# Third stage of a two-layer graph network: four accumulating squares on ScalarE in place of one square and VectorE's row sum

## What was changed

In the third stage ScalarE squares the 4 tiles of a chunk in four instructions of 64 columns, each of which also adds up its squares into one column of `t_var`. VectorE's sum over the squares is gone, and `t_root` waits for the squares' semaphore. Before it writes `t_var` for a chunk, `t_sq_` now waits until `t_rec` of the chunk two before is done.

```diff
             def t_sq_(c):
-                wait(act, t_var_sb, count(c - 2))
-                square(t_sq[:, c % 2], bank_t(c)[:, 0:TC * H], t_o_ps, t_sq_sb, c)
+
+                wait(act, t_rstd_sb, count(c - 2))
+                act.wait_ge(t_o_ps, count(c))
+                for t in range(TC):
+                    last = A(t_sq[:, c % 2, t * H:(t + 1) * H], bank_t(c)[:, t * H:(t + 1) * H], ACT.Square,
+                             accum_out=t_var[:, c % 2, t:t + 1])
+                last.then_inc(t_sq_sb, 1)
 
             def t_root(c):
-                std(t_std[:, c % 2], t_var[:, c % 2], t_var_sb, t_std_sb, c)
+                std(t_std[:, c % 2], t_var[:, c % 2], t_sq_sb, t_std_sb, c)
...
-
-            def t_var_(c):
-                variance(t_var[:, c % 2], t_sq[:, c % 2], t_sq_sb, t_var_sb, c)
...
                 dense(g_rec, node_step(m - 3))
-                edge(t_var_, c - 2)
                 dense(g_scale, node_step(m - 3))
```

## The program it belongs to

```python
def _L0_gnn_ref(node_features, edge_index, edge_features, ...):
    msg_in = jnp.concatenate([h_dst, h_src, edge_features], axis=1)
    messages = relu(msg_in @ W_m1 + b_m1) @ W_m2 + b_m2
    aggregated = segment_sum(messages, dst_idx, N)
    upd_in = jnp.concatenate([node_features, aggregated], axis=1)
    updated = relu(upd_in @ W_u1 + b_u1) @ W_u2 + b_u2
    return _layer_norm(node_features + updated, gamma, beta)

def _L1_gnn_ref(x, src, dst, W_self1, W_neigh1, b1, W_self2, W_neigh2, b2):
    def sage_conv(h, W_s, W_n, b):
        agg = segment_sum(h[src], dst, N) * inv_deg
        return h @ W_s + agg @ W_n + b
    return sage_conv(relu(sage_conv(x, W_self1, W_neigh1, b1)), W_self2, W_neigh2, b2)

x = _layernorm(x + _L0_gnn_ref(x, edge_index, edge_attr_16, ...))
x = _layernorm(x + _L1_gnn_ref(x, src, dst, ...))
```

## The kernel as it stood

| | before |
|---|---|
| time, median of 3 runs | 1366.35 us (1365.27 to 1366.46) |
| the profiled execution: time | 1367.17 us |
| the profiled execution: span | 1365.5 us |
| mean granted clock of TensorE | 0.979 |
| TensorE matmul (PE) busy | 1299.3 us, 95% |
| VectorE (DVE) busy | 1077.9 us, 79% |
| ScalarE (ACT) busy | 899.3 us, 66% |
| GpSimd (POOL) busy | 966.1 us, 71% |

### One profiled run, no edit

One profiled execution on the slowest core, in us unless ns is written; L12 is line 12 of the kernel. 1 busy time (PEld: TensorE's weight loads), 2 busy tenths in 40 slices (PEclk: granted clock), 3 DMA queues, 4 the chain that ended last, 5 costly groups with the idle time before them and its releaser, 6 DMA issues.

```text
span 1365.5 us, 27335 instructions
## 1 busy us (share of the span) xinstructions
PE 1299.3 (95%) x9228; PEld 1085.4 (79%) x9228; DVE 1077.9 (79%) x2108; ACT 899.3 (66%) x1815; POOL 966.1 (71%) x992
## 2 busy tenths in 40 slices
PE   4899999999999999799999999999999999999991
PEld 3677777778877777688988997888888888888880
DVE  4677777777777777588777776999999988888882
ACT  2366666666666666465666666777777777777771
POOL 6777777777777770567777762777777777777775
PEclk9799999999999999899999999999999999999996
DMA  5244444444444442367777774866676633333321
GB/s 154 71 105 103 105 116 119 113 105 113 106 101 103 118 129 62 100 171 198 185 206 203 188 188 124 197 175 180 174 179 174 179 87 95 100 97 101 97 87 41
DMA packets 298663, 179.18 MB, mean 131 GB/s; under 512 B 233379, under 2 KB 237805, under 8 KB 298503
## 3 DMA queue, kind: packets, MB, share of 16 engines
q1 hardware_dynamic: 265703, 144.78, 38.6%
q0 software_dynamic: 31424, 30.95, 9.9%
q10 hardware_dynamic: 1396, 1.68, 0.3%
HBM read 120.32 MB, written 60.01 MB: 132 GB/s over the span
## 4 chain that ended last, share of the span: by engine, by line
PE 91%; DVE 4%; ACT 1%; issue 1%; POOL 1%; DMA 1%; SPq 0%; DVEq 0%; ACTq 0%
PE psF L759 15%; PE psM L759 11%; PE psE L759 10%; PE psM L752 7%; PE psG L801 5%; PE psG L759 5%; PE psF L752 5%; PE psF L775 5%; PE psM L824 3%; PE psM L826 3%; PE psM L833 3%; PE psE L853 3%; PE psM L834 3%; PE psG L752 3%; PE psE L897 2%; PE psM L897 1%
## 5 line engine op out<-in xcount | busy, mean ns | idle before, releaser
L629 POOL DMA_INDIRECT er<-in_x,edges x376 | 361.7, 962 | 117.5 <-issue 112.5
L629 POOL DMA_INDIRECT er<-x_rows,rows x196 | 191.8, 979 | 112.7 <-issue 56.4
L629 POOL DMA_INDIRECT er<-h_rows,rows x196 | 194.4, 992 | 88.1 <-issue 59.4
L711 POOL DMA_INDIRECT out_rows<-held,edges x196 | 200.1, 1021 | 59.7 <-issue 59.4
L1445 DVE TENSOR_TENSOR_SCAN psM<-same,psM 64x512 f32<-64x512 f32 x98 | 125.0, 1275 | 12.0 <-ACT late L1017 6.1
L759 PE MATMUL psM<-bd_c,held 128*128 128x128 f32 x784 | 126.2, 277 | 0.1
L759 PE MATMUL psF<-bd_u,f_U 128*128 128x128 f32 x632 | 123.6, 278 | 0.8 <-ACT f_U L1029 0.8
L759 PE MATMUL psF<-bd_c,f_xT 128*128 128x128 f32 x632 | 123.2, 277 | 0.0
L1387 DVE TENSOR_REDUCE n_var<-held 128x8 f32<-128x512 f32 x98 | 66.1, 676 | 61.5 <-ACT held L1033 61.3
L759 PEld LDWEIGHTS psM<-bd_c,held 128*128 128x128 f32 x784 | 107.1, 192 | 8.9 <-DVE held L1399 4.1
L1037 ACT ACTIVATE f_std<-f_var,eps_c 128x8 f32<-128x8 f32 x196 | 58.0, 296 | 76.2 <-DVE f_var L1387 71.9
(11 more groups left out here) (231 smaller groups left out, 3631.2 us busy)
## 6 DMA issues: line engine op xcount, KB each, us to landing
xd<-in_x SPq DMA_DIRECT2D x98, 256.0 KB
out_rows<-g_out SPq DMA_DIRECT2D x98, 256.0 KB, 2.1
held<-src_line SPq DMA_DIRECT2D x49, 256.0 KB, 3.7
x_rows<-held SPq DMA_DIRECT2D x98, 128.0 KB
same<-same_line SPq DMA_DIRECT2D x98, 128.0 KB
inv<-inv_line SPq DMA_DIRECT2D x98, 128.0 KB
h_rows<-late SPq DMA_DIRECT2D x98, 128.0 KB
same<-same_line SPq DMA_DIRECT2D x49, 130.0 KB
```

What stands on the lines that cost most here:

```text
L629: pool.indirect_dma_start(into, None, table, bass.IndirectOffsetOnAxis(index, 0)).then_inc(s, 16)
L711: pool.indirect_dma_start(out, bass.IndirectOffsetOnAxis(edges[:, SIDX, t:t + 1], 0), held[:, t * H:(t + 1) * H], None, bounds_check=bound ...
```

## Timing with the edit

The edit hardly moved the run time (+0.16%).

| | before | after |
|---|---|---|
| time, median of 16 runs | 1366.49 us (1365.27 to 1369.32) | 1369.06 us (1367.26 to 1370.84) |
| profiled execution: time | 1367.17 us | 1369.85 us |
| profiled execution: span | 1365.5 us | 1368.2 us |
| busy, VectorE / ScalarE / GpSimd | 1077.9 / 899.3 / 966.1 us | 1067.3 / 912.9 / 962.5 us |
| first to last t_std (third stage) | 862.1 to 1111.8 us | 862.8 to 1120.6 us |

The ratio is 1.0016 with a 95% interval of 1.0009 to 1.0023: 0.16% or 2.6 us slower, a tenth of the 27 us that were forecast. The third stage grew by 257.8 - 249.7 = 8.1 us, and 2.7 us of that reached the end.

A forecast was written before the change was run, and what follows sets the result against it. The prediction took TensorE to set the pace in the third stage; 1.6 - 0.5 = 1.1 us more a step over 24.5 steps gave 1366 + 27 = 1393 us, 8 times in 10 between 1368 and 1420.

The forecast's parts named there:

- the 27 us that were forecast: Third stage: 1.1 us more a step over 24.5 steps, 27 us added to 1366 us; slower had chance 0.84.
- the stated range: Whole kernel's time: 8 times in 10 between 1368 and 1420 us.
- the 1.1 us: Third-stage step: 1.6 us of new ScalarE work less 0.5 us of slack, so 1.1 us more a step.
- the passing on: From the third stage to the kernel's end: all 27 us of the stage's growth were added to 1366 us.
- the bound of the whole: Between 861.8 and 1111.1 us: TensorE sets the pace, busy 60.00 of 60.00 us, chain of waits only its matmuls.
- ScalarE's new work: ScalarE, third stage: eight squares of 64 columns at 0.28 us each, 2.24 instead of 0.60, 1.6 us more a step.
- The slack in the loop: ScalarE's third-stage loop from f_sq_a to the next: its only slack was f_sq_a's wait for TensorE, about 0.5 us.
- VectorE's saving: VectorE, third stage: two sums of 0.38 us a step removed, outside the loop, no gain expected; faster had chance 0.03.
- The way it could stay the same: Third stage: squares overlap, sums store free, 0.96 us a pair, 0.4 us inside 0.5 us slack; 1366 us, chance 0.13.

The follow-up runs named there:

- those with the copy: Kernel before and changed kernel, each with VectorE's product g_out = g_r * g_rstd replaced by a reduction that only copies g_r: 1361.70 us and 1368.24 us.

## Looking back

### Why the prediction was wrong

**The main cause of the outcome.** The kernel ends with four scatters by which GpSimd writes the last chunk of edge rows. They wait for two things: that GpSimd is through with its scatters before them, and that the dense stream (the rows without edges) has stored its last result, g_out. The later of the two sets the time, and the change lengthened the dense stream, which had 6.2 us to spare. The last chunk's scatters can start 3.49 us after the last g_out begins (3.48 or 3.49 us in all five runs in which GpSimd waited there), which in the kernel before is 1341.84 + 3.49 = 1345.33 us; GpSimd reached them at 1351.54 us by its own unbroken stream. The change made the third stage 8.1 us longer and moved the last g_out to 1349.80 us, that way to 1353.29 us. GpSimd reached the same scatters at 1354.22 us: 2.7 us later than before, and that is the measured loss. With half of the scatters left out, so that the dense stream alone set the end, the same change cost 5.6 us; with GpSimd's long scatters taken away, 7.2 us.

**Which steps failed.** The forecast of 27 us was 1.1 us a step in the third stage, for 24.5 steps, passed on whole to the end. The larger failure is in the 1.1 us: the stage grew by 8.1 us, 0.34 us a step, so 19 us of the miss lie there. The other is the passing on: of the 8.1 us, 2.7 arrived. That 1369.06 us still lies inside the stated range, which began at 1368 us, is the width of the range and not the merit of its sum.

**What bounds the kernel.** The prediction took TensorE for the bound of the whole, as it was busy 60.00 of 60.00 us in the stage and filled 91% of the chain of waits, and passed each us of the stage on to the end. This transfer failed. TensorE was full in the stage, but the kernel ended with 1.29 us a scatter on GpSimd, and the last matmul stood at 1338 us in a span of 1365.5 us. A chain is followed back from one end; it does not say how near the second way is. Leaving out half of the scatters took 6.0 us off the kernel before.

**The size of ScalarE's new work.** This term was mis-sized most. The prediction estimated 0.28 us for an accumulating square of 64 columns. It measured 0.20 us, as its two instructions, the square and the read of the accumulator, each start 0.10 us after the one ahead. The eight took 1.58 us in place of 2.24, so 0.98 us was added a step and not 1.6: this term was too large by two thirds. In the stage the change cost 8.1 / 24 = 0.34 us a step and not 1.1.

**The slack in the loop.** The prediction took the loop through ScalarE's f_sq_a for the one that binds, with f_sq_a's wait for TensorE, 0.5 us, as its only slack. That wait is gone, as it said, but the loop was not the one that grew. From the first square to f_sq_a it is 2.43 us where it was 2.39: besides the 0.53 us of wait, ScalarE's instructions between them stand closer together (t_std 0.48 us behind g_xT in place of 0.64, f_sq_a 0.85 us behind g_xT in place of 1.79). The same 0.48 and 0.85 us stood in the kernel with VectorE's sums kept, so they do not come from t_std's being free of VectorE. What came later was t_std, 2.06 us behind the first square in place of 1.24. With VectorE's sums kept the stage grew by 0.54 us a step for 0.98 us of new work, as if 0.44 us had been slack; that this is near 0.5 is luck, as it is another loop.

**VectorE's saving.** The prediction held that it lies outside the loop and is worth nothing. That failed. With ScalarE's squares changed and VectorE's sums kept, the stage was 12.9 us longer; with the sums gone too, 8.1 us. The 4.8 us between, 0.20 us a step, is what VectorE's relief paid back: the two sums, and that t_std no longer waits for them, together. So a step is 0.98 - 0.44 - 0.20 = 0.34 us longer. A loop that binds after the change is another than the one priced: VectorE's t_rstd, the two products, t_mean, and on without a gap to g_r, then ScalarE's g_sq and on without a gap through the squares and g_xT to t_std, for which VectorE idles 0.60 us a step. Putting t_std ahead of g_xT halved that wait and made the stage 2.3 us shorter, so this loop was binding; the way through g_xT and TensorE is nearly as long, and which of the two is last was left open.

**The way it could stay the same.** The prediction named squares that overlap and sums that store for nothing, with a time of 1366 us. The squares did overlap, but the sums cost 0.10 us each, and the stage did grow. The time stayed within 2.6 us for a reason that the prediction did not have among its rivals, GpSimd's stream.

**Where GpSimd's 2.7 us came from.** Its scatters started 1.1 us earlier and took 3.7 us more in all, as 29 and not 20 of 196 were long (mostly 1.37 in place of 0.98 us). Every long one started 0.08 to 0.31 us behind the start of VectorE's g_out, whose two operands lie in SBUF. A VectorE reduction of the same size with one operand left none long. This agrees with the Trainium skill, "SBUF — State Buffer", section "Who interferes with whom": a VectorE instruction with two SBUF inputs contends with a GpSimd instruction that reads SBUF, a reduction never does. Scatter and product met more often after the change because nothing parted them: 28 products in a row, 6.82 us from one to the next, have a long scatter, where in the kernel before five steps of 7.09 to 7.17 us broke the row. The traces show this, no run tested it, and what made these five steps longer is open. The kernels with half of the scatters, and those with the copy, repeat it: five such steps without the change, none with it. In the gathers of the third stage the count of long ones went the other way, from 21 to 5. So the size of the 2.7 us is a matter of how the two streams happen to fall together; had GpSimd not been later in the changed kernel, the last store would still have held the last chunk back by 1353.29 - 1351.54 = 1.75 us, by the 3.49 us above.

### What to carry to other kernels

When a change slows the engine that fills the chain of waits, look at what the last instructions of the kernel wait for, and at how early each of the things that they need is there: what is early by some us can come later by as much at no cost. Here work taken from one of two engines that hand results back and forth without idle time paid back although neither filled the chain of waits; follow the whole loop in the timeline, instruction by instruction, before calling a saving worthless.

### What the runs showed of the hardware

- An accumulating activation is two instructions on ScalarE, and both overlap their neighbours: with 64 columns from PSUM each lasts 0.19 to 0.27 us, and the pair occupies 0.20 us in a row of them.
- A GpSimd scatter of 0.98 us takes 1.23 to 1.47 us when it starts 0.08 to 0.31 us after the start of a VectorE product of two SBUF tiles: the later it starts, the shorter it is, as all of them end 1.53 to 1.55 us after that start. It takes 1.03 us at most when it starts ahead of the product or 0.53 us and more after. With a reduction of the same size in the product's place none of 392 was long.
- Once they meet they go on meeting while the dense steps are even: in the last stretch of the changed kernel a dense step is 6.82 us, and four scatters of 1.287 and one of 1.67 us from start to start are 6.82 us too. Scatter and product met 28 times in a row.
